# Taking the cross-attention stage's first group of keys, and its row maxima, into the projections stage

## The diff under test

Group 0's keys and queries are loaded by the sync engine in the fourth key block of batch 1 of the projections, into a slot of its own that GpSimd set to zero in batch 0. Of its 32 max units 12 stand behind the dense tiles of batch 2 and 12 behind those of batch 3, and 8 behind the last queries; they take pairs of banks from the ring of four. Group 1's loads are issued behind the last query uploads, into memory of the dense weights, and no longer wait in the cross stage. The third key slot is zeroed by GpSimd after the first shifts. Memory is found by giving `norm_rows`, `sq`, one of the `own` rows and others the place of tiles that are no longer used. The semaphores that span the two stages are cleared after the cross stage, behind barriers of their own. Each group's scores now wait for the ones row of their slot.

```diff
+        def cross_key_loads(sp, g, q_slot, k_slot, s_key):
+
+            b, r0 = g // (NH // 4), g % (NH // 4) * 4 * CHD
+            for slot, src in ((q_slot, q_heads_d), (k_slot, k_heads_d)):
+                for par in range(2):
+                    for r in range(3):
+                        rows = slice(par * STEP + r * CHD, par * STEP + (r + 1) * CHD)
+                        part = src[b, (r // 2 if slot is q_slot else r % 2), r0:r0 + 4 * CHD, :]
+                        heads = part.rearrange("(a two r) n -> two r a n", two=2, r=CHD)
+                        sp.dma_start(slot[rows, :, :].bitcast(f32), heads[par]).then_inc(s_key, 16)
...
+        def cross_one_rows(sp, k_slot, s_one):
+
+            for par in range(2):
+                row = par * STEP + SHIFT
+                sp.dma_start(k_slot[row:row + 1, :, :].bitcast(f32), ones_d[0:2].rearrange("(o h) n -> o h n", o=1)).then_inc(s_one, 16)
+
+        def cross_max_unit(i):
+
+            quarters_of = len(MAX_STARTS)
+            return i % 2, i // 2 % quarters_of, i // (2 * quarters_of)
...
+            BEHIND_TILE = {2: [1, 2, 2, 2, 2, 2, 1, 0], 3: [1, 2, 2, 2, 2, 2, 1, 0]}
+            UNITS = 2 * ST * len(MAX_STARTS)
...
+            made += [("m", B, i) for i in last_units]
+            bank, before, owner, at_bank = {}, {}, {}, 0
+            for o in made:
+                wide = 2 if o[0] == "m" else 1
+                at_bank = -(-at_bank // wide) * wide % RING
+                mine = range(4 + at_bank, 4 + at_bank + wide)
+                bank[o], before[o] = mine[0], {owner[n] for n in mine if n in owner}
+                owner.update({n: o for n in mine})
+                at_bank = (at_bank + wide) % RING
+            bank_of_unit = {o[2]: n for o, n in bank.items() if o[0] == "m"}
...
-                dh, dl = sb("dense_h", [P, NW, D], f32r, ctx=ctx), sb("dense_l", [P, NW, D], f32r, ctx=ctx)
...
-                own = sb("own", [P, 3, S], ctx=ctx)
+                own_two = sb("own", [P, 2, S], ctx=ctx)
+                own = [own_two[:, 0, :], own_two[:, 1, :], sin_t[:, :]]
...
-                cT, norm_rows = sb("cT_x", [P, ET, S], ctx=ctx), sb("norm_rows", [P, S], ctx=ctx)
+                cT, norm_rows = sb("cT_x", [P, ET, S], ctx=ctx), cos_t
...
-                sq = sb("sq", [P, DT, S], ctx=ctx)
+                sq = w_raw
...
+                                if b == 1 and kb == 3:
+                                    sp.wait_ge(s["s_zero"], 2)
+                                    sp.wait_ge(s["s_uq"], 32 * ET)
+                                    for m in range(KEEP):
+                                        sp.wait_ge(s_uk[m], 32 * (ET * NB // KEEP))
+                                    cross_key_loads(sp, 0, q_slots[0], k_slots[0], s_keys[0])
+                                    cross_one_rows(sp, k_slots[0], s_first)
...
+                        sp.wait_ge(s["s_zero"], 5)
+                        cross_key_loads(sp, 1, q_slots[1], k_slots[1], s_keys[1])
+                        sp.wait_ge(s_first, 32)
+                        cross_one_rows(sp, k_slots[1], s_first)
...
+                            fills = {0: [q_slots[0], k_slots[0]], B - 1: [q_slots[1], k_slots[1], q_slots[2]]}.get(b, [])
+                            if b:
+                                pool.wait_ge(s["s_wd"], NW * (b + 1))
+                            for slot in fills:
+                                nc.gpsimd.memset(slot[:, :, :].bitcast(f32), 0.0).then_inc(s["s_zero"], 1)
...
+                        def find_maxima(units):
+
+                            for i in units:
+                                pair, quarter, q = cross_max_unit(i)
+                                at = bank_of_unit[i]
+                                dve.wait_ge(s["s_mf"], i + 1)
+                                nc.vector.tensor_reduce(out=quarters[:, 0, pair, :, q, quarter], in_=ps[:, at:at + 2, 0:MAXW],
+                                                        axis=AX.X, op=ALU.max).then_inc(s["s_mx"], 1)
...
+                                if n > 4:
+                                    find_maxima(units_of.get((b, n - 5), ()))
...
+                                find_maxima(units_of.get((b, j + 3), ()))
+                            find_maxima(units_of.get((b, NW - 1), ()))
...
+                        find_maxima(last_units)
...
+                                fill_maxima(b, units_of.get((b, n), ()))
...
+                        def fill_maxima(b, units):
+
+                            for i in units:
+                                pair, quarter, q = cross_max_unit(i)
+                                k0, at = MAX_STARTS[quarter], bank_of_unit[i]
+                                free(("m", b, i))
+                                if i == 0:
+                                    pe.wait_ge(s_keys[0], 16 * 12)
+                                for par in range(2):
+                                    rows = slice(par * STEP, par * STEP + SHIFT)
+                                    last = nc.tensor.matmul(ps[:, at + par, 0:MAXW], q_slots[0][rows, pair, q * P:(q + 1) * P],
+                                                            k_slots[0][rows, pair, k0:k0 + MAXW], start=True, stop=True)
+                                last.then_inc(s["s_mf"], 1)
...
+                        fill_maxima(B, last_units)
...
-            feed = [("max", 0, i) for i in range(maxima)] + [("turn", 0)]
+            feed = [("turn", 0)]
...
-            first = maxima + 1 + lead
+            first = 1 + lead
...
-                k_r = sb("kx_ring", [P, RING, 2, KPAD], f32r, ctx=ctx)
-                q_r = sb("qx_ring", [P, RING, 2, S], f32r, ctx=ctx)
+                k_slots = k_first + [sb("kx_last", [P, 2, KPAD], f32r, ctx=ctx)]
...
-                osb, att = sb("osb_x", [P, 2, S], ctx=ctx), sb("att_x", [P, S], ctx=ctx)
+                osb, att = sb("osb_x", [P, 2, S], ctx=ctx), sin_t
...
-                        load_keys(0)
-                        load_keys(1)
                         load_values(0)
                         sp.dma_start(cd[:, 0:ET, :], t["L1_xattn_cdense_w"].rearrange("(a p) n -> p a n", p=P)).then_inc(s["s_cw"], 16)
                         load_values(1)
-                        sp.wait_ge(s["s_zero"], 2 * RING)
-                        for par in range(2):
-                            row = par * STEP + SHIFT
-                            sp.dma_start(k_r[row:row + 1, :, :, :].bitcast(f32).rearrange("o i a n -> o (i a) n"),
-                                         ones_d[0:2 * RING].rearrange("(o h) n -> o h n", o=1)).then_inc(s["s_one"], 16)
+                        sp.wait_ge(s["s_zero"], 1)
+                        sp.wait_ge(s_one, 64)
+                        cross_one_rows(sp, k_slots[RING - 1], s_one)
...
+                        nc.gpsimd.memset(k_slots[RING - 1][:, :, :].bitcast(f32), 0.0).then_inc(s["s_zero"], 1)
...
-                        for i in range(RING):
-                            nc.vector.memset(q_r[:, i, :, :].bitcast(f32), 0.0).then_inc(s["s_zero"], 1)
-                            nc.vector.memset(k_r[:, i, :, :].bitcast(f32), 0.0).then_inc(s["s_zero"], 1)
+                        def find_row_max(g):
+
+                            nc.vector.tensor_reduce(out=row_max[:, g % 2, :],
+                                                    in_=quarters[:, g % 2, :, :, :, :].rearrange("p a r q k -> p (a r q) k"),
+                                                    axis=AX.X, op=ALU.max).then_inc(s["s_rm"], 1)
+
+                        find_row_max(0)
...
+        seam, cross_sems = stage("s_xk0 s_xk1 s_xone")
...
+        dense_h, dense_l = seam_sb("dense_h", [P, len(dense), D], f32r), seam_sb("dense_l", [P, len(dense), D], f32r)
+        kx_first, qx_first = seam_sb("kx_first", [P, 2, KPAD], f32r), seam_sb("qx_first", [P, 2, S], f32r)
+        quarters = seam_sb("quarters", [P, 2, 2, 2, ST, len(MAX_STARTS)], f32)
+        flat_h, flat_l = (x[:, :, :].rearrange("p a n -> p (a n)") for x in (dense_h, dense_l))
+        k_slots = [kx_first, flat_h[:, 0:2 * KPAD].rearrange("p (a n) -> p a n", n=KPAD)]
+        q_slots = [qx_first] + [flat_l[:, 2 * i * S:2 * (i + 1) * S].rearrange("p (a n) -> p a n", n=S) for i in range(2)]
+        low_first = [flat_l[:, n * S:(n + 1) * S] for n in range(4, 8)] + [flat_h[:, 7 * S:8 * S]]
+        projections(dense, dense_h, dense_l, k_slots, q_slots, quarters, cross_sems[0:2], cross_sems[2])
 
         h_all = sb("h_all", [P, B, DT, S])
-        cross_attention(h_all)
+        with seam:
+            cross_attention(h_all, k_slots, q_slots, low_first, quarters, cross_sems[0:2], cross_sems[2])
+            clear(cross_sems)
```

More of the change, by code:

```diff
@@ L1316, in program, with projections @@
         STEP, SHIFT = P // 2, P // 2 - 1
-        def projections(tiles):
+        def cross_key_loads(sp, g, q_slot, k_slot, s_key):
[14 more added lines that the diff above has]
+            return i % 2, i // 2 % quarters_of, i // (2 * quarters_of)
```

(84 more changed lines are left out.)

## What the kernel has to compute

```python
# x: [4, 512, 512], ctx: [4, 1601, 256]; everything is float32
x = gated_cross_attention(x, ctx)                     # one head of 512, then an RMS norm
mixed = where(vm, rms(x) @ v_qkv, rms(x) @ l_qkv)     # two experts, vm is a mask by token
x = x + where(vm, att @ v_dense, att @ l_dense)       # causal self-attention, 16 heads of 32
cq = heads(rms(x) @ cq_w, 16, 16)                     # cross-attention: 16 heads of 16
ck, cv = split(ctx @ ckv_w)                           # 1601 keys for each batch
p = softmax(cq / 4 @ ck.T)                            # [4, 16, 512, 1601]
x = x + (p @ cv) @ cdense_w
mi = rms(x)
x = x + where(vm, ffn_v(mi), ffn_l(mi))               # silu(mi @ gate) * (mi @ up) @ down, 1376 wide
```

## Where the time went without the edit

| what | before |
|---|---|
| time, median of 3 | 2217.01 us |
| profiled execution | 2219.43 us, span 2217.8 us |
| PE busy | 2034.4 us (92%) |
| VectorE (DVE) busy | 1412.4 us (64%) |
| ScalarE (ACT) busy | 990.1 us (45%) |
| GpSimd (POOL) busy | 476.3 us (21%) |
| mean granted TensorE clock | 0.951 |

### One profiled run, no edit

The page is one execution under the profiler, slowest core; times in us unless marked ns, Lnnn a source line. Parts: engine busy times, 40 slices in busy tenths (PEclk is TensorE's granted clock), DMA queues, the critical chain, the costliest instruction groups (busy, mean ns, idle before and its releaser), DMA issues. The chain is left out here.

```text
span 2217.8 us, 32320 instructions
## 1 busy us (share of the span) xinstructions
PE 2034.4 (92%) x12597; PEld 1328.4 (60%) x12614; DVE 1412.4 (64%) x1949; ACT 990.1 (45%) x1724; POOL 476.3 (21%) x483
## 2 busy tenths in 40 slices
PE   7999997999989995788669999999998799999997
PEld 5677765777755553677524444444434578778885
DVE  5324436666547774655588999999971565766563
ACT  1312315444425553444318888888885322221111
POOL 0221231332301112233100222231232112222111
PEclk9999998899969997999859999999999899999999
DMA  4212103333376653567462534534510333343332
GB/s 152 83 68 98 56 17 96 106 115 120 124 174 157 154 121 119 196 241 238 151 109 49 97 67 87 97 69 88 91 36 17 119 92 101 97 110 103 107 95 59
DMA packets 174799, 236.97 MB, mean 107 GB/s; under 512 B 26102, under 2 KB 103034, under 8 KB 172438
## 3 DMA queue, kind: packets, MB, share of 16 engines
q1 hardware_dynamic: 166488, 223.71, 37.3%
q0 software_dynamic: 7856, 10.90, 1.8%
q10 hardware_dynamic: 288, 0.08, 0.0%
HBM read 169.61 MB, written 62.91 MB: 105 GB/s over the span
## 5 line engine op out<-in xcount | busy, mean ns | idle before, releaser
L1984 DVE TENSOR_REDUCE quarters<-ps 128x2 f32<-128x804 f32 x512 | 483.0, 991 | 50.4 <-PE ps L2018 49.1
L1949 ACT ACTIVATE pT_x<-ps 128x512 f32<-128x512 f32 (+1 forms) x832 | 451.5, 595 | 104.9 <-PE ps L2046 77.4
L2018 PE MATMUL ps<-kx_ring,qx_ring 63*128 63x402 f32 x1024 | 233.7, 469 | 37.1 <-DMA kx_ring<-cross_k_by_part 25.2
L2061 PE MATMUL ps<-pT_x,vx_ring 128*17 128x256 f32 (+1 forms) x3328 | 261.4, 387 | 0.2 <-ACT osb_x L1931 0.2
L2018 PEld LDWEIGHTS ps<-kx_ring,qx_ring 63*128 63x128 f32 x1024 | 100.1, 193 | 229.9 <-DVE quarters L1984 124.1
L106 PE MATMUL ps<-mi_h,w_hi 128*128 128x512 f32 (+1 forms) x440 | 173.8, 395 | 10.7 <-DVE mi_l L2242 10.7
L2046 PE MATMUL ps<-qx_ring,kx_ring 64*128 64x512 f32 (+1 forms) x832 | 175.0, 417 | 6.2 <-ACT pT_x L1949 2.6
L107 PE MATMUL ps<-mi_h,w_lo 128*128 128x512 f32 (+1 forms) x440 | 173.2, 394 | 0.0
L108 PE MATMUL ps<-mi_l,w_hi 128*128 128x512 f32 (+1 forms) x440 | 172.6, 392 | 0.0
L2207 POOL TENSOR_TENSOR sg<-sg,keep_all 128x512 f32<-128x512 f32 (+1 forms) x55 | 88.1, 1603 | 382.4 <-ACT sg L2186 382.4
L1216 DVE TENSOR_REDUCE row_max_s<-ps 128x1 f32<-128x384 f32 (+3 forms) x176 | 109.4, 633 | 68.0 <-PE ps L1248 67.2
(11 more groups left out here) (315 smaller groups left out, 4305.2 us busy)
## 6 DMA issues: line engine op xcount, KB each, us to landing
kx_ring<-cross_k_by_part SPq DMA_DIRECT2D x96, 200.2 KB, 7.4
qkv_l<-self_q_by_part SPq DMA_DIRECT2D x48, 256.0 KB, 4.3
qkv_h<-self_k_by_part SPq DMA_DIRECT2D x48, 256.0 KB, 6.5
w_raw<-L_xattn_l_gate SPq DMA_DIRECT2D x40, 256.0 KB, 2.9
w_raw<-L_xattn_l_up SPq DMA_DIRECT2D x40, 256.0 KB, 2.9
w_raw<-L_xattn_l_down SPq DMA_DIRECT2D x40, 256.0 KB, 2.7
cross_v_by_group<-v_aug SPq DMA_DIRECT2D x16, 442.0 KB, 4.3
vx_ring<-cross_v_by_group SPq DMA_DIRECT2D x16, 442.0 KB, 10.2
```

The source lines that it names most:

```text
L1949: nc.scalar.activation(pT[0:kn, u % 3, j, :], ps[0:kn, 5 + v % 3, :], ACT.Exp, scale=SCALE)\
L1984: nc.vector.tensor_reduce(out=quarters[:, g % 2, pair, :, q, quarter], in_=ps[:, at:at + 2, 0:MAXW], axis=AX.X, op=ALU.max)\
L2018: last = nc.tensor.matmul(ps[:, at + par, 0:MAXW], q_r[rows, g % RING, pair, q * P:(q + 1) * P], k_r[rows, g % RING, pair, k0:k0 + MAXW], ...
L2061: last = nc.tensor.matmul(ps[j * HD:j * HD + CHD + 1, 4, queries], v_r[0:kn, g % RING, kt, j, :], pT[0:kn, u % 3, j, queries], start=kt == ...
```

## Forecast, written ahead of the run

The prediction took a serial stretch, with group 0's reductions VectorE-bound, to bound the kernel where the change acts. From 2217 us, less 22 gained there, plus 2 for barriers, it forecast 2197 us, 2186 to 2209 in 8 of 10 cases.

## Measured

About level: a run takes 0.41% less time than it did.

| what | before | after |
|---|---|---|
| time, median of 20 runs each | 2221.99 us (2214.64 to 2228.08) | 2213.1 us (2207.6 to 2215.64) |
| ratio | | 0.9959, 95% interval 0.995 to 0.9969 |
| profiled execution | 2219.43 us, span 2217.8 | 2208.24 us, span 2204.5 |
| PE busy | 2034.4 us | 2028.2 us |
| VectorE busy | 1412.4 us | 1394.4 us |

The account below looks back on a forecast made before the run.

Parts of the forecast that it names:

- what bounds the seam, and the new seam: Last query split to output weights' split: serial stretch; the latter ends at 1125 in place of 1147.3, 22 us gained.
- what 12 reductions cost a dense phase when the keys are there: Dense phases of batches 2 and 3: 12 reductions are 10.9 us on VectorE, expected to delay the add 6 us.
- the add to come 6 us later in each batch: plus 12 us in all: Residual add in batches 2 and 3: 12 reductions per batch delay it 6 us each, 12 us in all.
- The starting point: Whole kernel before the change: 2217 us, the time from which the forecast's sum starts.
- each batch grows by 15 us or more: Rival, dense phases: reductions hold up mask rows and ring banks, time near 2220 us; no chance of its own given.
- the barriers behind the cross stage: Behind the cross stage: the added pair of barriers takes back about 2 us.
- the clock at the seam: TensorE's clock, 0.50 in the serial stretch: recovers in steady scores as before, so it changes nothing.

## Afterwards

### Why the prediction was wrong

The main cause: the changed kernel gives back in batch 2 of the projections half of what it could gain, because TensorE takes its instructions in order and stands at the first max unit until group 0's keys have landed. It waits 8.2 us for that DMA, its granted clock falls to 0.50 (1.2 GHz) meanwhile, and the dense tiles behind the wait start at that level, the first of them at 1004.85 us, right behind the unit. With the load moved three key blocks ahead the batch was 11.1 us shorter (67.9 to 56.8) and the kernel took 2203.7 us against 2220.22 before, which is 16.5 us where the change as made gained about 9; with the reductions taken out of the batch and the wait alone left in, the batch was 11.6 us longer than without the wait (63.6 against 52.0) and the kernel slower by 10.6 us by the medians, 7.8 by the ratios to the kernel before.

- *Right: what bounds the seam, and the new seam.* The prediction had zeroing, loading and 32 reductions in series, and expected 21.7 us from the end of the last query split to the end of the split of the output weights (1103.3 to 1125). It measured 21.7 from start to start (1111.41 to 1133.12), in place of 56.1, with 9.22 us of it idle until the output weights were there, as was argued.
- *Right: what 12 reductions cost a dense phase when the keys are there.* Expected 6 us; batch 3 grew by 5.3, and batch 2 by 5.7 once the load was early.
- *Wrong: "the add to come 6 us later in each batch: plus 12 us in all".* This is the step that failed. Batch 2 grew by 16.8 us, both by 22.1. The step priced VectorE's work and not the arrival of the data, a term put at nothing without a reason: the change issues the loads at the end of batch 1, 7 us of time before the first unit wants them, while the trace before had shown 14.5 us from the first issue of such a set to its first reduction, a figure that the prediction used for group 1 only. With 17 us in place of the 6 for batch 2, the same sum gives 2208 us, 9 below the 2217 it starts from, and 9 is what the medians show.
- *The starting point.* The sum starts from 2217 us, the median of 3 runs; over 20 runs the same kernel took 2221.99. So 5 of the 16 us between 2197 and the measured 2213.1 are not the change's, and the other 11 are about what batch 2 took beyond its 6 (10.8 in the traces).
- *Half met, by another mechanism: "each batch grows by 15 us or more".* This way to about 2220 us was thought of as held-up mask rows and banks in both batches. One batch did grow by 16.8 us, but from the wait for the load, which was not thought of; the other grew by 5.3. That a batch came out as large as named there is luck.
- *Nearly right: the barriers behind the cross stage.* Expected 2 us; from the last add of the cross stage to the first feed-forward cast 4.7 us became 6.2, 1.4 more in the changed kernel's trace and 0.7 more in those of the four kernels made from it.
- *Right: the clock at the seam.* It stays at 0.50 until the steady scores are on, to about 1150 us in place of 1160 and a little more; it is the clock in batch 2 that was not foreseen.

The balance in the traces: 16.8 and 5.3 us lost in the batches, 34.4 gained at the seam, 0.3 lost behind it, 12.0 us in sum; the medians say 9. The profiled execution after was 4.9 us under its kernel's median and the one before 2.6 under its own, and the 2.3 us between these are most of the gap; why, stays open. Of the 34.4 us, early loading and zeroing alone are worth 18.7 (the seam with all 32 reductions in the tail took 37.4 us), and taking 24 reductions out of the tail 15.7, for which the batches pay 22.1 with the wait, about 11 without it. Without the wait, too, they are of unlike worth: 12 reductions in the tail cost 5.0 us there and 5.7 in batch 2, so batch 2's gain nothing, while the other 12 cost 10.7 in the tail and 5.3 in batch 3.

Why the load is slow is argued, and no run here shows it alone. Each of its transfers fills 16 partitions, and from 995 to 1000 us, with everything issued later still behind them, the trace shows 128 GB/s with the DMA engines' share at 1.03. From 1005 to 1010 us it shows 395 GB/s at the same share; those are uploads, and a load of the context, over 128 partitions. The Trainium skill, "SBUF — State Buffer", section "Door 1: The DMA port swizzle", says that bandwidth goes by how many SBUF ports a transfer's partitions reach, and measured 104 GB/s for a transfer of 1 MiB into 16 partitions. The 128 GB/s of several smaller transfers here lie above that, and far nearer to it than to 395. For the clock, the Trainium skill, "TensorE: Matmul & The Clock Gate", section "What's actually happening", says that the slow level is the default and activity releases it; the 0.50 behind an 8.2 us idle TensorE agrees.

### What to carry to other kernels

When work is pulled ahead into an earlier stage, price when its inputs arrive at the new place, not only what it costs the engines there: an in-order engine holds everything behind it, and here a load that started 7 us ahead and needed 15 took about half of the gain. Issue such loads one phase earlier, or put the first consumer later. And before spreading work out of a serial tail, look at what else the tail waits for: the first 12 reductions more there cost 5.0 us, about what a dense phase paid for the same 12, and only the next 12 cost 10.7.

### What was not expected of the hardware

A wait of 8.2 to 8.6 us of TensorE in the middle of a dense stretch cost its batch 11.1 to 11.6 us, because the work behind it began at half clock: the 512-column matmuls behind it took 0.63 us each in place of 0.39. And a set of twelve transfers into 16 partitions each (1.6 MB) held the DMA engines at a share of 1.03 with 128 GB/s moved (995 to 1000 us), and uploads of 442 KB issued behind it landed after 10.1 us instead of 3.9.
